# A top-k router's weighing, ranking and gathering: from a block of its own into the slots of the attention before it

## The chip, the cores and the metric

One core of one Trainium2 chip runs the whole kernel. The metric is device time in microseconds (us). The five engines are named as in the profile: PE (TensorE, with PEld for its weight loads), DVE (VectorE), ACT (ScalarE), POOL (GpSimd) and SP, which here only issues DMAs. They run side by side, each in the order of its own instruction list, and wait for each other by semaphores.

## What is computed

A decoder of two layers over 16 batches of 128 tokens with 128 features. Layer 0 is a self attention, a cross attention (both with 16 small heads of 8 features, each followed by an add and a layer norm) and a routed block; layer 1 is a wide-head attention, a small-head cross attention and a recurrence. The change touches the routed block of layer 0, which for each batch does this:

```
w      = X @ router_w + router_b             # one weight per token
chosen = the 16 tokens with the largest w, ties by position     # of 128
t      = X[chosen]                           # gathered rows
t      = t + attention(rmsnorm(t)) ; t = t + w * ffn(rmsnorm(t))  # 15 keys, masked, rope by position
X      = layernorm(X + scatter of t's rows)
```

## The kernel before

X, the activations of all 16 batches, lies in SBUF as 128 tokens by 16 batches by 128 features.

**Small-head attention** (`small_head_attention`, lines 274 to 749). Called for layer 0 with both attentions as two stages: N = 32 pairs of stage and batch. Each engine has a function `slot(t)`, called for t = -8 to 37, in which it does one step for several pairs at once: PE computes scores of pair t and shifted scores of pair t-1, values of t-2, and the output product of t-4; DVE takes the maxima of pair t in two halves (L628), splits them into three bf16 parts (L637 to L643), adds the residual of pair t-4 (L653) and takes its statistics (L667, L669), and for t+6 below 32 multiplies by the rope table (L675); POOL normalises pair t-5 into X (L701 to L708). The order of the work inside a slot is written out by hand; there is no planner. PE's second half of a slot begins with a causal mask product (L385) that waits for DVE's first maxima; the first half of the next slot comes after the transposes of the split maxima (L533) and of ON (L537). Slots 32 to 37 have no scores and drain the pipeline. SP issues the stacking DMAs of the slots and, in the even slots from 0 to 14, eight later loads.

**Routed block** (`routed_ffn`, lines 766 to 1228), a block of its own that starts when all engines have left the attention. For all batches together:
- *weigh*: X times the router row on DVE and POOL (L1029, L989), sums (L1031, L1033), plus the bias (L1036);
- *rank*: the weights are spread to 128 columns (L1039), transposed on PE (L829) into four PSUM banks, compared on DVE with the own weight for equal and for greater-or-equal (L1044, L1045), masked for ties on POOL (L994), summed (L1047, L1049) and subtracted (L1052);
- *select and gather*: one-hot matrices (L1060, L1063), then sixteen f32 products of zero-padded one-hots with X (L846) into PSUM, copied to `tokens` (L1066);
- *front of the block's attention*: transposes of the tokens (L857), mask columns (L862), qkv and router products (L874, L875), the dense mask (L880), rope tables (L852), then on DVE the mask (L1089, L1093), the scaling of qkv by the rms (L1095), the rope (L1100 to L1111, two SBUF sources each), after which the key products start on PE (L895). On POOL the rms power (L1002), the cast of a key mask that only layer 1 needs (L1000) and the scaling of X (L1007) run beside it.
- ACT scales weights at the block's start (L953 to L962) and spreads biases (L946); PE multiplies those (L836, L838).

A helper records the DVE operations `tt` and `total`, so that they have the lines L1023 and L1026 in the profile, and ACT's `out_of` has L940.

Of the kernel before, what the change touches and what calls it, by code (L numbers as in the profile page):

```python
# [27 lines left out]
MB = 4  # L28
# [93 lines left out]
def setup_small_heads(nc, ps, sb, packs, X, dram):  # L122

    S_ps, PT_ps, O_ps, M_ps = ps
    with ExitStack() as ctx:
# [8 lines left out]
        bias_spread, bias_product = sem("bias_spread"), sem("bias_product")  # L134
# [25 lines left out]
        def _(pe):  # L160
# [7 lines left out]
            pe.wait_ge(bias_spread, 1)  # L168
            nc.tensor.matmul(O_ps[:, 0:D], sb["spread"][:, 0:D], sb["a_o"][:], start=True, stop=True)\
                .then_inc(bias_product, 1)  # L170

        @block.vector
        def _(dve):
# [67 lines left out]
            for u in range(UH):  # L241
# [14 lines left out]
                .then_inc(bias_spread, 1)  # L256
            dve.wait_ge(bias_product, 1)
# [16 lines left out]
def small_head_attention(nc, name, banks, sb, X, stages, own_outputs=None, later_loads=None):  # L274
# [7 lines left out]
    steps = own_outputs is not None  # L282
# [4 lines left out]
    OT_ps, mT_ps, Y_ps = banks[:, 7, 0:2 * S], banks[:, 7, 2 * S:2 * S + S // 2].bitcast(BF16), banks[:, 7, 3 * S:4 * S]  # L287
    xT, QK, parts, rest, Vx, terms_of = sb["xT2"], sb["QK"], sb["parts"], sb["rest"], sb["Vx"], sb["stacked"]
# [35 lines left out]
    with ExitStack() as ctx:  # L324
# [4 lines left out]
        rope_prod, rope_sum, keys_masked = sem("rope_prod"), sem("rope_sum"), sem("keys_masked")  # L329
# [12 lines left out]
        if steps:  # L342
            xr_done, xr_ready, gates_done, gates_ready, terms, c_ready = (
                sem(n) for n in ("xr_done", "xr_ready", "gates_done", "gates_ready", "terms", "c_ready"))
        block = ctx.enter_context(nc.Block())
        slots_of = range(-8, N + 6)

        def has(b):
            return 0 <= b < N

# [29 lines left out]
        def _(pe):  # L380
# [58 lines left out]
            def queries_and_keys(b):  # L439
# [3 lines left out]
                after(pe, rope_prod, rope_fronts(b))  # L443
# [102 lines left out]
        def _(act):  # L546
# [32 lines left out]

            def slot(t):  # L580
# [28 lines left out]
                if has(n):  # L609
                    act.wait_ge(ont_done, n + 1)  # L610
                    after(act, out_done, n)
                    if steps and has(zx):
                        act.wait_ge(xr_done, zx + 1)
                    nc.scalar.activation(sb["ONT"][:], ONT_ps, ACT.Copy).then_inc(ont_ready, 1)
                if steps and has(zx):
                    act.wait_ge(xr_done, zx + 1)
                    nc.scalar.activation(sb["xr"][:], xr_ps, ACT.Copy).then_inc(xr_ready, 1)
                if has(t + 8) and even:
                    act.wait_ge(xt_done, (t + 8) // 2 + 1)
                    nc.scalar.activation(xT[:, (t + 8) // 2 % 3, :], xT_ps, ACT.Copy).then_inc(xt_ready, 1)  # L620
            for t in slots_of:
                slot(t)

        @block.vector
        def _(dve):
# [19 lines left out]
            def slot(t):  # L645
# [8 lines left out]
                if has(n):  # L654
# [6 lines left out]
                                            bc(sb["rden"][:], 2, HD), ALU.mult).then_inc(on_ready, 1)  # L661
                if has(t):
# [9 lines left out]
                if has(t + 6) and roped(t + 6):  # L672
                    dve.wait_ge(qk_done, front(t + 6) + 1)
                    after(dve, rope_sum, rope_fronts(t + 6))
                    nc.vector.tensor_tensor(sb["RP"][:], QK_ps, stage(t + 6)["rope"], ALU.mult).then_inc(rope_prod, 1)  # L675

# [15 lines left out]
            if steps:  # L692
                dve.wait_ge(c_ready, B + 1)

        @block.gpsimd
        def _(pool):
# [14 lines left out]
            def slot(t):  # L711
                n, v = t - 3, t - 5
                if has(v):
                    normalise(v)
                if has(n):
# [33 lines left out]
            pool.wait_ge(x_new, N)  # L749

# [15 lines left out]
def routed_ffn(nc, ps_all, sb, X, late_loaded):  # L766
# [7 lines left out]
    with ExitStack() as ctx:  # L774
        ev, nth = counted(
            nc, ctx, "ffn",
            tensor="spread_t0 spread_t1 spread_t2 spread_t3 biases gathered tables tokens_t masks_u selected_t qkv "
                   "dense_mask k0 k1 k2 k3 v0 v1 v2 v3 attended_t "
                   "projected x1n_t hidden0 hidden1 ff",
            scalar="biases_spread qkv_scaled weights_scaled biases_sb xsT u_ready selT_ready exps "  # L780
                   "attended_sb x1n_sb hidden_sb0 hidden_sb1 tanhs0 tanhs1",
            pool="weighed_late zeroed eq_masked key_mask rstd scaled_x later_biases rstd2",
            vector="weighed_early summed_early summed_late weights spread0 spread1 spread2 spread3 eq0 eq1 eq2 eq3 ge count_ge "
                   "count_eq rank factor select_padded select tokens_ready squares square_sum mean_square "
# [10 lines left out]
        scores4, upper4 = ps_all[:, 0:4, :], ps_all[:, 4:8, :]  # L795
# [6 lines left out]
        wt, sel, rank = sb["wt"], sb["sel"], sb["rank"]  # L802
        sel_flat = sel[:].rearrange("p b r -> p (b r)")
# [8 lines left out]
        def padded(t, more=0):  # L812

            return big[:, SB + t * NB * 128:SB + (t + 1) * NB * 128 + more]


# [3 lines left out]
        EARLIER, LATER = slice(0, B // 2), slice(B // 2, B)  # L820
# [3 lines left out]
        def _(pe):  # L824

            for c in range(4):
                pe.wait_ge(ev[f"spread{c}"], nth[f"spread{c}"])
                for b in range(4 * c, 4 * c + 4):
                    last = nc.tensor.transpose(banks[c][:, (b % 4) * S:(b % 4 + 1) * S],  # L829
                                               big[:, b * S:(b + 1) * S], sb["ident"][:])  # L830
                last.then_inc(ev[f"spread_t{c}"], 1)
# [966 lines left out]
```

## Time and profile before

| | us |
|---|---|
| median of 3 runs (757.16 to 762.73) | 758.04 |
| the profiled execution | 760.23 |
| its span, first to last instruction | 758.4 |
| mean granted TensorE clock, share of 2.4 GHz | 0.914 |
| PE / DVE / ACT / POOL busy, share of the span | 76% / 67% / 50% / 40% |

Layer 0's two attentions end at about 246.4 us of the span, the routed block takes from there to 341.2 us, and the rest is layer 1. A share over the whole span says little here: each of these stages has its own limit, so a stage is read from the timeline of its stretch, and in it from the idle time in square brackets and who ended it.

### The profile page before, as it was taken

How to read it: one execution, taken by the hardware profiler on the slowest of the kernel's cores; microseconds unless marked ns; L12 is line 12 of the kernel's file. 1: busy time of each engine (PE TensorE's matmuls, PEld its weight loads, DVE VectorE, ACT ScalarE, POOL GpSimd, SP SyncE). 2: the span in 40 equal slices, each digit the busy share in tenths (PEclk: the TensorE clock that was granted, in tenths of full speed). 3: DMA queues.
4: the chain of work that ended last, by engine and by line, in shares of the span. 5: the costliest groups of instructions: out<-in, count | busy, mean ns of one | idle time of the engine just before them, and what ended most of it. 6: DMA issues, size and time to landing. Idle time of an engine off the chain costs nothing. (4 is left out here: it accounts for less than half of the span.)

```text
span 758.4 us, 18640 instructions
## 1 busy us (share of the span) xinstructions
PE 573.1 (76%) x7149; PEld 457.0 (60%) x7166; DVE 507.9 (67%) x1102; ACT 382.1 (50%) x775; POOL 301.8 (40%) x502
## 2 busy tenths in 40 slices
PE   1678889898886275347899999999997487778860
PEld 1456677666553264226688788788775256667750
DVE  5468787667664939574667767777774367777637
ACT  1467666555543300113666666666663355656633
POOL 1324566455424520021344544544545424343425
PEclk9999999999999678567999999999999669999995
DMA  4455453312300000000000000000000223121001
GB/s 131 104 165 173 134 156 78 77 46 50 78 3 2 0 1 1 0 0 15 4 8 6 3 7 3 3 7 3 1 1 2 69 64 79 43 50 37 3 1 56
DMA packets 43513, 31.54 MB, mean 42 GB/s; under 512 B 2992, under 2 KB 41648, under 8 KB 42800
## 3 DMA queue, kind: packets, MB, share of 16 engines
q1 hardware_dynamic: 43008, 30.25, 15.2%
q8 instruction: 49, 0.80, 0.4%
q10 hardware_dynamic: 432, 0.29, 0.2%
q14 instruction: 24, 0.20, 0.1%
HBM read 9.56 MB, written 1.05 MB: 14 GB/s over the span
## 5 line engine op out<-in xcount | busy, mean ns | idle before, releaser
L628 DVE TENSOR_REDUCE mx<-banks 128x8 f32<-128x1024 f32 x96 | 117.4, 1223 | 85.7 <-PE banks L396 85.7
L1497 POOL TENSOR_TENSOR P<-P,rinv 128x1024 f32<-128x1024 f32 x32 | 60.7, 1898 | 94.2 <-DVE rinv L1446 94.2
L1309 PE MATMUL banks<-xT,loaded_last 128*128 128x128 f32 x512 | 69.5, 288 | 0.4 <-ACT xT L1421 0.4
L549 ACT ACTIVATE PT<-banks 128x1024 f32<-128x1024 f32 x48 | 49.3, 1027 | 34.2 <-PE banks L414 34.1
L1309 PEld LDWEIGHTS banks<-xT,loaded_last 128*128 128x128 f32 x512 | 64.2, 202 | 2.5 <-ACT xT L1421 0.7
L549 ACT ACTIVATE P<-banks 128x1024 f32<-128x1024 f32 x48 | 49.3, 1027 | 28.4 <-PE banks L414 28.4
L1378 ACT ACTIVATE PT<-banks 128x1024 f32<-128x1024 f32 x32 | 32.8, 1025 | 55.7 <-PE banks L1290 55.7
L1386 ACT ACTIVATE QW<-banks,d_qbs,d_qs 128x128 f32<-128x128 f32 x128 | 48.1, 460 | 19.3 <-PE banks L1309 19.3
L414 PE MATMUL banks<-big,minus 64*128 64x128 bf16 x768 | 56.8, 225 | 0.0
L739 POOL TENSOR_TENSOR big<-big 128x512 f32<-128x512 f32 x24 | 27.8, 1159 | 68.7 <-ACT big L570 68.3
L1442 DVE TENSOR_REDUCE rsum<-P 128x8 f32<-128x1024 f32 x32 | 39.0, 1220 | 21.4 <-ACT P L1373 21.4
L701 POOL TENSOR_TENSOR ve<-mv,eps 128x1 f32<-128x1 f32 x48 | 10.8, 224 | 100.5 <-DVE mv L669 100.5
L1282 PEld LDWEIGHTS banks<-KW,QW 64*128 64x128 f32 x512 | 31.4, 187 | 26.8 <-issue 22.9
L533 PE MATMUL banks<-identb,mxb 128*128 128x128 bf16 x48 | 10.6, 221 | 48.5 <-DVE mxb L643 48.4
L1282 PE MATMUL banks<-KW,QW 64*128 64x128 f32 x512 | 37.2, 284 | 11.8 <-DVE P L1437 11.8
L1434 DVE TENSOR_REDUCE mx<-banks 128x8 f32<-128x1024 f32 x32 | 39.1, 1222 | 9.3 <-PE banks L1282 9.3
L409 PE MATMUL banks<-KW 64*128 64x128 bf16 x544 | 41.4, 229 | 0.2
L1437 DVE TENSOR_TENSOR P<-banks,mx 128x1024 f32<-128x1024 f32 x32 | 39.2, 1225 | 2.5 <-PE banks L1290 0.6
L533 PEld LDWEIGHTS banks<-identb,mxb 128*128 128x128 bf16 x48 | 4.6, 96 | 59.5 <-issue 51.0
L414 PEld LDWEIGHTS banks<-big,minus 64*128 64x128 bf16 x768 | 39.3, 99 | 0.0
L745 POOL TENSOR_TENSOR big<-big 128x512 bf16<-128x512 f32 x24 | 27.8, 1158 | 27.2 <-ACT big L592 27.1
L1373 ACT ACTIVATE P<-P 128x1024 f32<-128x1024 f32 x32 | 34.1, 1066 | 8.4 <-DVE P L1437 8.4
(317 smaller groups left out, 1582.8 us busy)
## 6 DMA issues: line engine op xcount, KB each, us to landing
KW<-big SPq DMA_DIRECT2D x102, 128.0 KB, 2.5
VW<-big SPq DMA_DIRECT2D x42, 128.0 KB, 2.6
loaded_last<-in_last_dram SPq DMA_DIRECT2D x2, 768.0 KB, 4.9
loaded_late<-in_late_dram SPq DMA_DIRECT2D x1, 1026.0 KB, 5.8
loaded_late<-in_late_dram SPq DMA_DIRECT2D x1, 1025.5 KB, 5.4
ctx<-in_ctxT_dram SPq DMA_DIRECT2D x1, 1024.0 KB, 5.2
QW<-in_repeat_dram SPq DMA_DIRECT2D x1, 1024.0 KB, 5.1
kmask<-in_mask_BxS_ik_dram SPq DMA_DIRECT2D x1, 1024.0 KB, 5.2
```

The lines of the kernel that those rows point to most:

```text
L409: nc.tensor.matmul(T_ps[:, j, e * S:(e + 1) * S], st[rows, 4 * g + e, 1, cols], st[rows, 4 * g + e, 0, cols], start=not causal, stop=False ...
L414: last = nc.tensor.matmul(T_ps[:, j, e * S:(e + 1) * S], sb["minus"][rows, 4 * g + e, :], sb["mT"][rows, b % 2, :], start=False, stop=True ...
L549: nc.scalar.activation(probs[b % 2][:, u, :, :].rearrange("p h q -> p (h q)"), T_ps.rearrange("p a c -> p (a c)"), ACT.Exp).then_inc(exp_r ...
L628: nc.vector.tensor_reduce(sb["mx16"][:, :, 4 * g:4 * g + 4], S_ps.rearrange("p j (e k) -> p j e k", k=S), op=ALU.max, axis=AX.X).then_inc( ...
L1282: last = nc.tensor.matmul(S_ps[:, e, a * S:(a + 1) * S], sb["QW"][rows, p, HP * u + a, :], keys[rows, p, HP * u + a, :], start=True, stop= ...
L1309: last = nc.tensor.matmul(bank[:, e * S:(e + 1) * S], weight[:, pair * 128:(pair + 1) * 128], sb["xT"][:, q, :], start=True, stop=True)
L1373: nc.scalar.activation(sb["P"][:, u, :, :], sb["P"][:, u, :, :], ACT.Exp).then_inc(exp_ready, 1)
L1386: last = nc.scalar.activation(sb["QW"][:, q, pair, :], (bank_a, bank_b)[c][:, e * S:(e + 1) * S], ACT.Identity, bias=sb["d_qbs"][:, pair:p ...
L1434: nc.vector.tensor_reduce(sb["mx"][:], unit, op=ALU.max, axis=AX.X).then_inc(max_ready, 1)
L1437: nc.vector.tensor_tensor(sb["P"][:, u, :, :], unit, bc(sb["mx"][:], 2, S), ALU.subtract)\
L1442: nc.vector.tensor_reduce(sb["rsum"][:, u, :], sb["P"][:, u, :, :], op=ALU.add, axis=AX.X)\
L1497: nc.gpsimd.tensor_tensor(sb["P"][:, u, :, :], sb["P"][:, u, :, :], bc(sb["rinv"][:, u, :], 2, S), ALU.mult).then_inc(p_ready, 1)
```

## The change

The routing is done batch by batch inside the slots of layer 0's second attention (pairs 16 to 31, z = 0 to 15), and the list of slots grows by two, to t = 39. For batch z = t-21 POOL weighs X (one product, after it has normalised it), and DVE sums it at the end of the slot. One slot later PE transposes the spread weight, DVE makes both comparisons and, at the slot's end, the two sums and the one-hot. One slot after that PE makes two products with the one-hot (the gathered tokens, already transposed, and the mask columns), each 16 columns wide, at the end of its slot, and ACT copies them out. ACT's weight scaling goes to the ends of slots 20 to 25. The routed block begins with the transposes and qkv products of the gathered tokens. Zero padding, the wide comparisons and the gather products are gone. POOL casts the key mask after the rms power. Some semaphores of the setup are merged, with the same order.

```diff
 # PE, slot(t): zg = t - 6
+            def others_spread(z):
+                pe.wait_ge(weight_step, 2 * z + 2)
+                nc.tensor.transpose(others_ps, sb["wt"][:, z:z + 1].to_broadcast([S, S]), sb["ident"][:])\
+                    .then_inc(others_done, 1)
+            def chosen(z):
+                pe.wait_ge(rank_step, 2 * z + 2)
+                nc.tensor.matmul(chosen_ps[:, 0, :], X[:, z, :], sb["sel"][:, z, :], start=True, stop=True)
+                nc.tensor.matmul(chosen_ps[:, 1, :], sb["amask"][:, min(z, MB - 1), :], sb["sel"][:, z, :],
+                                 start=True, stop=True).then_inc(chosen_done, 1)
...
+                if t == N - B:
+                    after(pe, late_loaded, 16 * LATE_LOADS if routes else 0)
...
+                    if routed(t - 7):
+                        pe.wait_ge(compared, 2 * (t - 7 - (N - B)) + 2)
                     if has(n):
                         pe.wait_ge(o_ready, n + 1)
                         # ... transposes of O, ot_done
+                    if routed(zg):
+                        others_spread(zg - (N - B))
                     if has(y):
                         nc.tensor.matmul(Y_ps, sb["ONT"][:], stage(y)["o"][:], start=True, stop=True).then_inc(out_done, 1)
...
+                if routed(t - 8):
+                    pe.wait_ge(chosen_ready, t - 8 - (N - B) + 1)
                 if has(o):
...
+                if routed(t - 7):
+                    chosen(t - 7 - (N - B))           # last of the slot, behind the transpose of ON
 # ACT, slot(t)
+                    if routed(t - 7):
+                        act.wait_ge(chosen_done, t - 7 - (N - B) + 1)
                     nc.scalar.activation(sb["ONT"][:], ONT_ps, ACT.Copy).then_inc(ont_ready, 1)
...
+                if routed(t - 7):
+                    chosen_out(t - 7 - (N - B))       # one copy, 128x32
...
+                if routes:
+                    later_weights(t - (N - B + 4))    # the scalings of L953 to L962, slots 20 to 25
 # DVE, slot(t)
+                if routed(zg):
+                    comparisons(zg - (N - B))         # behind ON (L660), ahead of maxima(t, 1)
                 if has(t):
                     maxima(t, 1)
                     split_maxima(t)
...                                                   # statistics of y, rope product
+                if routed(zg):
+                    ranks(zg - (N - B))
+                if routed(t - 5):
+                    weights(t - 5 - (N - B))
+            def weights(z):
+                dve.wait_ge(weighed, z + 1)
+                nc.vector.tensor_reduce(own, sb["fg"][:], op=ALU.add, axis=AX.X).then_inc(weight_step, 1)
+                dve.wait_ge(weight_step, 2 * z + 1)
+                nc.vector.tensor_scalar(own, own, sb["c_rb"][:], None, ALU.add).then_inc(weight_step, 1)
+            def comparisons(z):
+                dve.wait_ge(others_done, z + 1)
+                nc.vector.tensor_tensor(sb["XG"][:, 0, :], others_ps, own.to_broadcast([S, S]), ALU.is_ge)...
+                nc.vector.scalar_tensor_tensor(out=sb["XG"][:, 1, :], in0=others_ps, scalar=own, in1=sb["upper"][:], ...)
+            def ranks(z):
+                nc.vector.tensor_reduce(counts, sb["XG"][:], op=ALU.add, axis=AX.X).then_inc(rank_step, 1)
+                dve.wait_ge(rank_step, 2 * z + 1)
+                nc.vector.tensor_scalar(sb["sel"][:, z, :], sb["iota"][:], counts[:, 1:2], counts[:, 0:1], ALU.add, ALU.is_equal)...
 # POOL, slot(t): v = t - 5, behind normalise(v)
+                    nc.gpsimd.tensor_tensor(sb["fg"][:], X[:, z, :], sb["c_rw_row"][:], ALU.mult).then_inc(weighed, 1)
 # routed_ffn, PE: weighing, ranking, gathering (L826 to L869) removed; it begins with
+            # transposes of chosen -> tokens_t; qkv and router products -> qkv; tables; dense_mask;
+            # transposes of sel -> selected_t; then biases (L835 to L839) behind tokens_ready, biases_spread
+            pe.wait_ge(ev["roped"], nth["roped"])
+            pe.wait_ge(ev["biases_sb"], nth["biases_sb"])
 # routed_ffn, POOL
-            # weighing, zeroing, tie masks, key mask cast (L989 to L1000)
             pool.wait_ge(ev["mean_square"], nth["mean_square"])
             # rms power (L1002)
+            nc.gpsimd.tensor_copy(key_mask, key_mask.bitcast(I32)).then_inc(ev["key_mask"], 1)
             pool.wait_ge(ev["factor"], nth["factor"])
             # scaled_x (L1007)
 # routed_ffn, DVE: L1029 to L1064 removed
+            dve.wait_ge(ev["tokens_t"], nth["tokens_t"])
             # tokens copy (L1066), squares, mean square (L1073)
+            # factor, from the counts
```

## Rows read from the trace of the kernel before

**Rows 1.** Windows: stretch, length, busy (count) PE PEld DVE ACT POOL, clock, DMA.
```profile
194.96:231.30 36.34, 30.97 (x553) 20.47 (x551) 24.10 (x61) 18.09 (x31) 12.30 (x30) 1.00 0.12 29
231.30:246.45 15.15, 8.18 (x122) 5.26 (x119) 5.18 (x24) 4.63 (x11) 7.79 (x23) 0.89 0.01 2
246.45:280.70 34.25, 15.78 (x94) 14.71 (x94) 24.23 (x38) 7.16 (x24) 15.47 (x12) 0.75 0.00 1
```
**Rows 2.** Timeline of the routed block's front: start, us, operation [idle before <-releaser].
```profile
246.93 0.21 ACT L944 ACTIVATE d_qs<-loaded_first 128x8 f32<-128x8 f32 x1 [3.76 <-PEq L324]
...
265.61 6.07 PE L846 MATMUL banks<-X,big 128*128 128x128 f32 x32 [6.55 <-DVE sel L1023]
...
271.72 0.43 DVE L1066 COPY tokens<-banks 128x256 f32<-128x256 f32 x1 [6.17 <-PE banks L846]
...
273.61 0.30 PEld L874 LDWEIGHTS banks<-loaded_late,xsT 128*128 128x128 f32 x2
...
275.37 0.69 PE L880 MATMUL banks<-sel,umask 128*128 128x128 f32 x4
...
280.73 8.33 PE L895 MATMUL banks<-roped,QW 128*128 128x256 f32 x30 [4.66 <-DVE roped L1023]
```
**Rows 3.** Timeline of DVE, slots 29 and 30, without the rope product.
```profile
217.05 1.23 DVE L628 TENSOR_REDUCE mx<-banks 128x8 f32<-128x1024 f32 x1 [0.78 <-PE banks L396]
...
219.39 0.18 DVE L669 BATCH_NORM_AGGREGATE mv<-bn 128x2 f32<-128x6 f32 x1
220.82 1.23 DVE L628 TENSOR_REDUCE mx<-banks 128x8 f32<-128x1024 f32 x1 [1.25 <-PE banks L396]
```
**Rows 4.** Timeline, slots 23 and 24, with the rope product.
```profile
174.13 0.20 PEld L502 LDWEIGHTS banks<-loaded_constants,big 128*128 128x128 f32 x2
...
180.70 1.23 DVE L628 TENSOR_REDUCE mx<-banks 128x8 f32<-128x1024 f32 x1 [0.64 <-PE banks L396]
```
**Rows 5.** Timeline of the routed block: operations of the sizes that the slots get.
```profile
272.37 0.97 PEld L862 LDWEIGHTS banks<-sel,amask 128*128 128x128 f32 x8
...
272.64 0.42 DVE L1026 TENSOR_REDUCE ss<-sq 128x2 f32<-128x256 f32 x1
```
**Rows 6.** Timeline of the last slots of the attention.
```profile
243.22 0.80 PE L506 MATMUL banks<-loaded_second,ONT 128*128 128x128 f32 x2 [0.37 <-ACT ONT L614]
...
244.06 0.29 DVE L653 TENSOR_TENSOR Y<-banks,XB 128x128 f32<-128x128 f32 x1 [1.13 <-PE banks L506]
...
244.75 0.18 DVE L669 BATCH_NORM_AGGREGATE mv<-bn 128x2 f32<-128x6 f32 x1
...
245.98 0.45 POOL L708 TENSOR_SCALAR X<-Y,nmean,rstd 128x128 f32<-128x128 f32 x1
```
**Rows 7.** Timeline, POOL and DVE side by side, in the block and in layer 1.
```profile
259.70 1.89 POOL L1000 CAST kmask<-kmask 128x2048 f32<-128x2048 int32 x1
...
273.34 0.70 POOL L1002 TENSOR_TENSOR rms<-ss,mhalf 128x2 f32<-128x2 f32 x1 [11.75 <-DVE ss L1073]
...
274.01 3.61 POOL L1007 TENSOR_TENSOR P<-X,factor 128x2048 f32<-128x2048 f32 x1
...
278.04 0.55 DVE L1100 TENSOR_TENSOR rot<-qkv,cs 128x128 f32<-128x128 f32 x1
...
663.30 0.17 DVE L639 TENSOR_TENSOR mx_left<-mx,mxb 128x16 f32<-128x16 f32 x1
663.42 1.16 POOL L739 TENSOR_TENSOR big<-big 128x512 f32<-128x512 f32 x1 [4.79 <-ACT big L570]
663.51 1.09 DVE L641 CAST mxb<-mx_left 128x16 bf16<-128x16 f32 x1
```
**Rows 8.** Windows of the routed block, columns as in the first group.
```profile
272.00:276.00 4.00, 3.88 (x25) 3.11 (x24) 2.07 (x8) 1.04 (x3) 2.66 (x2) 1.00 0.00 0
276.00:280.72 4.72, 0.06 (x1) 0.00 (x0) 4.40 (x10) 0.00 (x0) 2.66 (x4) 0.98 0.00 0
280.72:284.70 3.98, 3.97 (x11) 3.27 (x12) 0.29 (x1) 0.00 (x0) 0.00 (x0) 0.59 0.00 0
```

More of the change, by code:

```diff
@@ L344, in small_head_attention, with routed @@
                 sem(n) for n in ("xr_done", "xr_ready", "gates_done", "gates_ready", "terms", "c_ready"))
+        if routes:
+            weighed, weight_step, others_done, compared, rank_step, chosen_done, chosen_ready, scaled = (
+                sem(n) for n in ("weighed", "weight_step", "others_done", "compared", "rank_step", "chosen_done",
+                                 "chosen_ready", "scaled"))
         block = ctx.enter_context(nc.Block())
-        slots_of = range(-8, N + 6)
+        slots_of = range(-8, N + (8 if routes else 6))
         def has(b):
             return 0 <= b < N
+        def routed(b):
+            return routes and N - B <= b < N
         @block.sync
@@ L714, in slot @@
                     normalise(v)
+                if routed(v):
+                    z = v - (N - B)
+                    pool.wait_ge(x_new, v + 1)
+                    after(pool, weight_step, 2 * z)
+                    nc.gpsimd.tensor_tensor(sb["fg"][:], X[:, z, :], sb["c_rw_row"][:], ALU.mult).then_inc(weighed, 1)
                 if has(n):
@@ L839, in _ @@
                 .then_inc(ev["biases"], 1)
-            pe.wait_ge(ev["select"], nth["select"])
-            pe.wait_ge(ev["select_padded"], nth["select_padded"])
+            pe.wait_ge(ev["roped"], nth["roped"])
             pe.wait_ge(ev["biases_sb"], nth["biases_sb"])
-            for t in range(NT):
-                for e in range(NB):
-                    last = nc.tensor.matmul(banks[7][:, t * 128:(t + 1) * 128], padded(t)[:, e * 128:(e + 1) * 128],
-                                            X3[:, NB * t + e, :], start=(e == 0), stop=(e == NB - 1))
@@ L848, in _ @@
-            last.then_inc(ev["gathered"], 1)
-            pe.wait_ge(late_loaded, 16 * LATE_LOADS)
-            pe.wait_ge(ev["weights_scaled"], nth["weights_scaled"])
-            for t in range(NT):
-                last = nc.tensor.matmul(banks[5][:, t * 64:(t + 1) * 64], sel_flat[:, t * 128:(t + 1) * 128],
-                                        sb["cs_table"][:].rearrange("p m c -> p (m c)"), start=True, stop=True)
-            last.then_inc(ev["tables"], 1)
-            pe.wait_ge(ev["tokens_ready"], nth["tokens_ready"])
@@ L856, in _ @@
-            for t in range(NT):
-                last = nc.tensor.transpose(banks[6][:, t * 128:(t + 1) * 128], sb["tokens"][:, t, :], sb["ident"][:])
-            last.then_inc(ev["tokens_t"], 1)
-            for m in range(MB):
-                end = B if m == MB - 1 else m + 1
-                last = nc.tensor.matmul(banks[4][:, m * TOP:end * TOP], sb["amask"][:, m, :],
-                                        sel_flat[:, m * TOP:end * TOP], start=True, stop=True)
-            last.then_inc(ev["masks_u"], 1)
@@ L865, in _ @@
-            pe.wait_ge(ev["ge"], nth["ge"])
-            for t in range(NT):
-                last = nc.tensor.transpose(banks[0][:, t * 128:(t + 1) * 128], sel_flat[:, t * 128:(t + 1) * 128],
-                                           sb["ident"][:])
-            last.then_inc(ev["selected_t"], 1)
-            pe.wait_ge(ev["xsT"], nth["xsT"])
-            for t in range(NT):
-                tile = sb["xsT"][:, t * 128:(t + 1) * 128]
-                nc.tensor.matmul(banks[1 + t][:, 0:3 * D], tile, sb["c_qkv"][:], start=True, stop=True)
-                last = nc.tensor.matmul(banks[3][:, t:t + 1], tile, sb["c_rw"][:], start=True, stop=True)
@@ L876, in _ @@
-            last.then_inc(ev["qkv"], 1)
-            pe.wait_ge(ev["u_ready"], nth["u_ready"])
-            pe.wait_ge(ev["xsT"], nth["xsT"])
-            for t in range(NT):
-                last = nc.tensor.matmul(banks[6][:, t * 128:(t + 1) * 128], sb["umask"][:, t * 128:(t + 1) * 128],
-                                        sel_flat[:, t * 128:(t + 1) * 128], start=True, stop=True)
-            last.then_inc(ev["dense_mask"], 1)
-            pe.wait_ge(ev["roped"], nth["roped"])
-            pe.wait_ge(ev["selT_ready"], nth["selT_ready"])
@@ L1074, in _ @@
                 .then_inc(ev["mean_square"], 1)
+            nc.vector.tensor_scalar(sb["factor"][:], sb["counts"][:, :, 0], KC + 0.5, 1.0, ALU.is_gt, ALU.add)\
+                .then_inc(ev["factor"], 1)
             dve.wait_ge(ev["tables"], nth["tables"])
```

184 lines of the change are left out of this document (89 added, 95 removed).

## The prediction

> **What bounds the kernel now.** I read the busy time by stretch first, then the timeline of the routed block's front, then that of the slots that would take the work over.
>
> The front of the routed block lasts 34.25 us, and no engine fills it: DVE is busy for 24.23 us, PE for 15.78, POOL for 15.47 [rows 1]. It is one chain. PE stands idle for 6.55 us before the gather because DVE is still ranking, then DVE for 6.17 us before the token copy because PE gathers, then PE for 4.66 us before the key products because DVE scales and ropes [rows 2]. From the block's first instruction (246.93, called F below) to the key products (280.73) it takes 33.8 us. Whatever leaves this chain is gained in full, if it comes back nowhere else.
>
> The slots are a loop of DVE and PE. DVE is busy 24.10 of 36.34 us, PE 30.97 [rows 1]. DVE's gaps lie in two places: 0.78 us ahead of the second maxima, and 1.25 us between the statistics and the next slot's first maxima; both end with PE's scores [rows 3]. In slots up to 25, which also have the rope product, the second gap is 0.64 us [rows 4]. So DVE has room for about 2 us a slot in the right places, and PE, which ends both gaps, has none where it runs without a pause. The drain of the pipeline (15.15 us) is a chain again, with DVE busy for 5.18 us and PE for 8.18 [rows 1].
>
> **The change, part by part.**
>
> *The front (gain).* In the new block PE transposes the gathered tokens first. Its last product in the drain took 0.80 us for two passes [rows 6], and the loads of two transposes take 0.20 us at the full clock [rows 4]; I allow 0.8 us, doubled clock time and latency included. DVE's copy (0.43 [rows 2]), square, sum (0.42 [rows 5]) and a small operation (0.18, as in [rows 3]) with gaps end at F+2.4. Then POOL: power 0.70, key mask cast 1.89, scaling of X 3.61 [rows 7], together 6.2, so POOL is busy to about F+8.65. PE's qkv, router and mask products took from 273.61 to 276.06, or 2.45 us [rows 2], at the full clock [rows 8]; at half clock they are 4.9, and with the rope tables, which now come between, they end between F+3.6 and F+6.2. I take F+5.2. From the mask (276.06) to the first rope product (278.04) DVE needed 2 us, so the rope is ready to start at F+7.2.
>
> There it meets POOL. A small cast of DVE that began while POOL's 1.16 us operation ran took 1.09 us instead of the 0.17 of its neighbour, to the very end of POOL's; and the first rope product took 0.55 us beside POOL [rows 7], against the 0.28 us that I estimate from Y, of the same size [rows 6]. So I hold the rope until F+8.65. The GPSIMD Engine Reference of the Trainium skill (section Specifications) says that POOL shares its SBUF interfaces with VectorE and contends with instructions that have two SBUF inputs; the rope products have two. By that rule the hold is real, by a free rope the key products would start 1.45 us earlier.
> From its first product's start to the key products the rope took 2.69 us, 0.27 of it held. With the two bias additions of POOL in between (0.3) the key products start at F+8.65+2.4+0.3 = F+11.35. **Front: 33.8 - 11.35 = 22.45 us less.**
>
> *The clock of the key products (gain).* Before, PE did nothing for 4.7 us ahead of them; the granted clock was 0.98 over that stretch and 0.59 in the 3.98 us after it [rows 8]: they began at 1.2 GHz. In the new block the bias products (about 2.4 us for 18 passes, by the 0.12 us of a load in [rows 5]) come later and keep PE at work to F+8, which leaves 3.3 us of idling. I take it that the clock stays at 2.4 GHz: 3.98 x (1 - 0.59) = **1.6 us less**; the other end is 0.
>
> *The slots (cost).* PE's two narrow products stand between the maxima's transpose and the next scores, on the loop. No row shows them; the nearest is the same mask product, 8 loads in 0.97 us [rows 5], so 4 loads are 0.48 us; the low end, if they cost no more than four loads of a transpose, is 0.40, and if the narrow moving side halves them, 0.24. I take 0.48. They stand in slots 23 to 30 ahead of a full slot: 8 x 0.48 = 3.8. The weight's transpose is half of 0.20 us [rows 4], in the six slots (22 to 26, 28) in which PE has no pause: 0.6. DVE's two comparisons (0.29 each, as Y in [rows 6]) fit into the 0.78 us gap. The two sums and two small operations (0.42 + 0.2 + 0.28 + 0.2, hardly overlapping: 1.05) fit into 1.25 us, and into 0.64 + 0.48 in the slots with the rope, by a hair. **Slots: 4.4 us more.** If DVE's gaps did not cover, each slot would take up to 1.6 us more.
>
> *The drain (cost).* Here DVE's order binds. The output product of the last pair waited for nothing but ON's copy (243.22 [rows 6]). Now the transpose of batch 13's weight stands in front of it on PE, and that weight is summed at the end of DVE's slot 34, behind Y of pair 30, ON, comparisons, statistics and ranks. I follow the delays: 0.4 from slot 31's products, 0.5 and 0.1 each in slots 32 and 33, so Y of pair 30 comes 1.6 us later, at 243.3, and the weight is done 2.7 us behind that (Y, reciprocal and ON 0.8, comparisons 0.4, statistics 0.5, ranks and sum 1.0); the output product starts at 246.2, 2.95 us late. From the last Y (244.06) to F were 2.87 us. Now follow comparisons (0.6), statistics (0.4; Y to aggregate is 0.69 in [rows 6]), ranks and sum (1.1), then twice transpose 0.4, comparisons 0.5, ranks and sum 1.1 (the second without the sum, 0.6), two products at half clock 0.85, ACT's copy 0.3, the block's end 0.5: 7.3 us, 4.4 more. **Drain: 2.95 + 4.4 = 7.35 us more.**
>
> *At nothing.* POOL's weighing is as long as its other 128x128 operations (0.45 [rows 6]) and POOL is busy a third of the slots [rows 1]; were it late, the sum that waits for it would hold DVE and the next maxima behind it for as long. ACT's scaling and its 128x32 copy fall in ACT's half idle slots [rows 1]; uncovered they would add their own length, 0.2 to 0.7 us, in six slots. ON's copy on ACT now waits for the narrow products; it is needed only in the next slot, and in the drain, where I counted it. No DMA is added or moved; PE's wait for late loads stands at slot 16, behind the last load's issue in slot 14. The setup's merged semaphores keep their order.
>
> **Sum:** -22.45 - 1.6 + 4.4 + 7.35 = -12.3 us. The profiled execution took 760.23 us (span 758.4), which becomes 747.9; it stands 2.2 above the median of 758.04, from which I get 745.7, so **746**.
>
> **The bounds.** Low: no hold of the rope (-1.45) and narrow products at 0.24 (-2 in the slots, -1 in the drain) give 741.3. High: no clock gain (+1.6), PE at half clock to the mask (+1), and end-of-slot work held behind POOL (+4.8, next) give 753.1, or 755 with transposes and semaphores each a little dearer.
>
> **Rivals.**
> 1. *DVE's end-of-slot work is held by POOL* (0.22). In slots 22 to 25 it falls beside POOL's normalising and weighing, 0.45 us each [rows 6]; held for both, less 0.07 of room, it adds 0.85 x 4 = 3.4, and in the drain 0.45 three times, 1.4. Without the clock's gain as well: 746 + 4.8 + 1.6 = 752.4. For it: the cast of 1.09 us [rows 7]. Against: the sums read one tensor. Advanced Engine Details and Errata of the Trainium skill (section VectorE Performance Modes) lets two-port VectorE instructions and GpSimd block each other, and by its conditions the one-hot could be such an instruction.
> 2. *The gaps are no room* (0.07, slower). If the comparisons' wait for PE and the end-of-slot sums each stand on the loop, a slot gets 0.48 + 0.1 + 0.58 + 1.05 + 0.9 = 3.1 us, nine of them 28; with the drain 35.3 against a gain of 24: about 769. It decides from (24 - 7.35) / 9 = 1.85 us a slot. Against it: both gaps end with PE, not with DVE's own work [rows 3].
> 3. *Cheaper than counted* (0.13): the low bounds, 741.5.
> 4. *The routing isn't overlapped but strung out behind the attention* (0.05): one scratch tile per step, so each batch waits for the one before; if the drain kept 24 us of it, the time is 758. Against: a batch's three steps lie in three slots, and each scratch is free a slot later.
> My forecast has 0.53.
>
> **How the numbers follow.** Within 1% (7.6 us) no change can be told, so faster means below 750.5, slower above 765.6. Faster: forecast 0.50, cheap case 0.13, a third of rival 1: 0.70. The same: 0.03 of the forecast, the rest of rival 1, most of rival 4: 0.22. Slower: 0.08. The range 741 to 755 holds the forecast, rivals 1 and 3.
>
> **What would show it.** From the block's first instruction to the key products some 11 us; the first rope product lasting until POOL's scaling of X ends; the key products' first four us at a clock near 1. Slots 23 to 30 about 0.5 us longer each, with idle time of DVE still ended by PE; maxima that begin right behind DVE's small operations would speak for rival 1 or 2. Between the last Y and the block some 7 us. It is wrong if slots grow by over 1.2 us or the drain by over 10.

## The result, and the profile after

The changed kernel takes 751.05 us in the median of 4 runs (747.9 to 751.79), the kernel before 757.73 in 4 runs on that chip. The ratio of the runs is 0.9889 with a 95% interval of 0.986 to 0.9919: so the gain is clear of the noise, but small. The prediction had set 1% as the least that it would call faster, below 750.5; the median of 751.05 lies just on the other side, in what it had called the same. 746 was predicted, with a range of 741 to 755.

Between the two profiled executions (758.4 and 748.5 us of span) the time moved like this. Each figure is the difference of two starts in the timelines; "first maxima" are DVE's of a slot's first half, F is the routed block's first instruction.

| stretch, us | before | changed |
|---|---|---|
| start to first maxima of slot 21 | 159.55 | 159.05 |
| first maxima of slot 21 to those of slot 31 | 67.74 | 71.25 |
| slot 31 to last Y | 16.77 | 19.67 |
| last Y to F | 2.87 | 8.56 |
| F to key products | 33.80 | 11.26 |
| key products to masked scores | 13.28 | 13.96 |
| masked scores to the end | 464.39 | 464.75 |

So 22.5 us left the front, and 12.8 came back: 3.5 in the slots, 8.6 in the drain, 0.7 in the key products. The first and the last row are no work of the change: over the kernels below they lie between 157.7 and 162.7 and between 460.7 and 465.4 and follow no edit, while the stretches between them repeat to 0.04 us in two executions of the changed kernel. For effects of 1 or 2 us these are the better measure, and I read each experiment by them first.

The front, from the timeline of the changed kernel (start, us, operation, idle time and its releaser):

```profile
258.53 0.21 ACT L1015 ACTIVATE d_qs<-loaded_first 128x8 f32<-128x8 f32 x1 [0.55 <-PEq L327]
...
259.25 0.42 DVE L1077 COPY tokens<-banks 128x256 f32<-128x256 f32 x1 [2.65 <-PE banks L927]
...
263.39 3.61 POOL L1053 TENSOR_TENSOR P<-X,factor 128x2048 f32<-128x2048 f32 x1
...
265.29 0.39 PE L953 MATMUL banks<-loaded_late,fT 128*128 128x128 f32 x2
...
265.79 1.35 DVE L1113 TENSOR_TENSOR rot<-qkv,cs 128x128 f32<-128x128 f32 x1
267.06 0.54 DVE L1115 TENSOR_TENSOR rot<-qkv,cs 128x128 f32<-128x128 f32 x1
...
269.79 9.80 PE L966 MATMUL banks<-roped,QW 128*128 128x256 f32 x30 [4.11 <-DVE roped L1069]
...
273.68 1.29 DVE L1132 TENSOR_TENSOR big<-banks,roped 128x512 f32<-128x512 f32 x2 [3.94 <-PE banks L966]
```

The first rope product lasts until POOL's scaling of X ends (263.39 + 3.61 = 267.00), as predicted, and the key products start 11.26 us behind F. But PE had been idle for 4.11 us by then, and the windows of that stretch (length, then busy time of PE, PEld, DVE, ACT, POOL, then the clock) show the same fall to 1.2 GHz as before [rows 8]:

```profile
265.50:269.80 4.30, 0.19 (x3) 0.01 (x1) 4.10 (x8) 0.45 (x2) 2.63 (x4) 0.93 0.00 0
269.80:273.70 3.90, 3.90 (x9) 3.15 (x10) 0.02 (x1) 0.00 (x0) 0.00 (x0) 0.50 0.00 0
```

The windows that answer to [rows 1] show what the slots and the drain took on: DVE from 24.1 to 32.4 us and from 5.2 to 16.1.

```profile
194.00:232.99 38.99, 34.29 (x562) 23.25 (x564) 32.43 (x98) 19.32 (x42) 16.09 (x39) 1.00 0.12 29
232.99:257.40 24.41, 15.02 (x205) 12.14 (x199) 16.10 (x63) 6.55 (x18) 10.06 (x28) 0.82 0.01 2
257.40:269.80 12.40, 7.49 (x41) 6.00 (x41) 8.06 (x19) 3.86 (x14) 7.26 (x6) 0.78 0.00 1
```

In a slot without the rope product, DVE's two gaps have shrunk from 0.78 and 1.25 us [rows 3] to 0.31 and 0.55, and PE still ends both. On PE the two narrow products (L501, L502) now stand ahead of the next causal mask (L398). Timeline of slots 29 and 30:

```profile
219.34 1.23 DVE L696 TENSOR_REDUCE mx<-banks 128x8 f32<-128x1024 f32 x1 [0.31 <-PE banks L409]
...
221.60 0.31 PEld L501 LDWEIGHTS banks<-sel,X 128*128 128x128 f32 x2
...
221.83 0.30 PEld L502 LDWEIGHTS banks<-sel,amask 128*128 128x128 f32 x2
...
221.97 0.21 PEld L398 LDWEIGHTS banks<-causal,identb 128*128 128x128 bf16 x2
...
223.47 1.23 DVE L696 TENSOR_REDUCE mx<-banks 128x8 f32<-128x1024 f32 x1 [0.55 <-PE banks L409]
```

From 221.60 to 221.97 is 0.37 us; the slots from 27 to 30 grew by 0.35 to 0.46 us each.

In the drain, the weight's transpose (L496) waits for DVE's sum the last three times, and the last output product, whose Y is at 249.97, stands behind the first of these waits:

```profile
249.06 0.45 PE L496 MATMUL banks<-loaded_constants,wt 128*128 128x128 f32 x1 [1.33 <-DVE wt L756]
...
252.38 0.45 PE L496 MATMUL banks<-loaded_constants,wt 128*128 128x128 f32 x1 [1.79 <-DVE wt L756]
...
254.78 0.45 PE L496 MATMUL banks<-loaded_constants,wt 128*128 128x128 f32 x1 [1.27 <-DVE wt L756]
...
256.75 0.58 PE L501 MATMUL banks<-sel,X 128*128 128x16 f32 x2 [0.74 <-DVE sel L773]
```

### The profile page after: what moved, and what is told of

It reads as the page before. It is cut to its first block and busy times, and to the rows that moved or that the text cites. A ratio compares the mean times of both kernels' runs of the same rounds, so it can differ in the third digit from the quotient of the medians.

```text
span 748.5 us, 18854 instructions
## 1 busy us (share of the span) xinstructions
PE 574.2 (77%) x7190; PEld 458.8 (61%) x7190; DVE 514.9 (69%) x1179; ACT 384.6 (51%) x789; POOL 300.7 (40%) x512
```

## The experiments

All start from the changed kernel. In the table are the stretches of each profiled execution, the median, and the ratio to the kernel before on the same chip.

| kernel | slots 21 to 31 | to last Y | to key products | to masked scores | median | ratio (95%) |
|---|---|---|---|---|---|---|
| c0, the changed kernel again | 71.25 | 19.67 | 19.84 | 13.94 | 750.45 | 0.9877 (0.9852 to 0.9903) |
| e1 | 70.40 | 19.27 | 19.45 | 11.69 | 745.5 | 0.9801 (0.9748 to 0.9855) |
| e2 | 71.24 | 19.29 | 19.00 | 11.70 | 748.25 | 0.9831 (0.9773 to 0.9889) |
| e3 | 71.25 | 19.66 | 18.78 | 11.69 | 743.34 | 0.9796 (0.9738 to 0.9854) |
| e4 | 71.25 | 19.68 | 19.83 | 11.69 | 745.04 | 0.9799 (0.9748 to 0.985) |
| e5 | 70.62 | 18.81 | 19.93 | 13.14 | 745.32 | 0.9813 (0.9777 to 0.9849) |
| e6 | 71.25 | 19.67 | 19.49 | 11.69 | 747.93 | 0.9826 (0.9789 to 0.9863) |
| e7 | 71.26 | 19.32 | 18.89 | 13.48 | 748.84 | 0.9868 (0.9831 to 0.9905) |
| e8 | 71.36 | 19.71 | 19.84 | 13.88 | 750.69 | 0.9882 (0.9841 to 0.9923) |
| e9 | 69.86 | 17.91 | 18.04 | 11.69 | 742.49 | 0.978 (0.9749 to 0.9811) |
| e10 | 69.86 | 18.26 | 18.48 | 11.69 | 742.38 | 0.9792 (0.9764 to 0.9821) |
| e11 | 69.85 | 17.90 | 18.73 | 11.59 | 742.99 | 0.9802 (0.9758 to 0.9845) |

Medians and stretches go together only roughly: against c0, e3's median is 7.1 us lower and its four stretches together 3.3, e4's 5.4 and 2.25, e2's 2.2 and 3.5. One execution of each kernel is traced; where the rest lies is open.

**e4, PE kept busy ahead of the key products.**

```diff
+            for c in range(4):
+                nc.tensor.matmul(banks[4], sb["ident"][:], X[:, 4 * c:4 * c + 4, :].rearrange("p b d -> p (b d)"),
+                                 start=True, stop=True)
             pe.wait_ge(ev["roped"], nth["roped"])
```

> Four f32 products of 512 columns, into a bank that nobody reads, fill PE's idle 4.1 us ahead of the key products (an addition that computes nothing used). Theory (the key products lose time because the clock falls in that pause): granted clock 1.00 instead of 0.50 in their first 3.9 us, DVE's first wait for them 2 us instead of 3.94, total about -2 us. Rival (DVE's own products bound that stretch): the clock stays up and the masked scores come no earlier, total 0; if the products last longer than the pause, up to 1 us slower.

The windows ahead of the key products and behind their start:

```profile
267.10:271.20 4.10, 3.44 (x9) 1.18 (x7) 3.96 (x8) 0.45 (x2) 2.50 (x4) 1.00 0.00 0
271.20:275.20 4.00, 3.93 (x18) 3.49 (x19) 1.81 (x4) 0.00 (x0) 0.00 (x0) 1.00 0.01 4
```

The clock stays at 1.00, DVE's first wait is 2.16 us instead of 3.94, and the stretch to the masked scores 2.25 us shorter; no other stretch moves. The clock's fall costs 2.25 us, and it comes from PE's pause.

**e3, the rope without POOL.**

```diff
-            pool.wait_ge(ev["factor"], nth["factor"])
+            pool.wait_ge(ev["roped"], nth["roped"])
             nc.gpsimd.tensor_tensor(P3, X3, bc(sb["factor"][:], 2, D), ALU.mult).then_inc(ev["scaled_x"], 1)
```

> POOL's scaling of X (3.61 us) and the bias additions behind it start only when the rope is done. Theory (POOL holds the rope): the first rope product takes 0.3 us instead of 1.35, the next two 0.3 instead of 0.54, and the key products start 1.4 to 1.7 us earlier. Then PE has been idle for some 2.6 us instead of 4.1, and since the granted clock fell about 3.5 us after PE's last product, the key products start at 2.4 GHz: DVE's first wait for them about 2 us instead of 3.94. Total -3 to -3.6 us, or -1.5 if the clock falls all the same. Rival (the rope products have that length by themselves): rope as long as before, total 0 or slower, as the scaling comes later.

```profile
266.65 0.29 DVE L1113 TENSOR_TENSOR rot<-qkv,cs 128x128 f32<-128x128 f32 x1
...
269.10 3.61 POOL L1053 TENSOR_TENSOR P<-X,factor 128x2048 f32<-128x2048 f32 x1 [5.35 <-DVE roped L1069]
...
271.17 1.29 DVE L1132 TENSOR_TENSOR big<-banks,roped 128x512 f32<-128x512 f32 x2 [2.16 <-PE banks L966]
```

The rope products take 0.29 us each (1.35, 0.54, 0.54 and 0.28 before the edit), from the first to the key products 2.42 us pass instead of 4.03, and the clock stays up. The scaling now lies where DVE waits for the key products anyway. The key products came only 1.06 us earlier, since the rope started 0.56 later: PE's first products ran at 1.2 GHz for longer in this execution. Together 3.3 us, as expected. That the rope is held, and by POOL, is shown. That the edit alone keeps the clock up is not: the late rise also pushed PE's last product back, so that PE's pause was only 2.02 us, and in e1 and e2 below, which leave the front alone, the clock stayed up too. With the rise as in the changed kernel's first trace I estimate a pause of 2.5 us: there the last bias product ends 15.71 us behind the last Y and the rope starts 15.82 behind it, and 2.42 us follow here.

**e1, the narrow products ahead of the value products.**

```diff
                 if routed(t - 8):
                     pe.wait_ge(chosen_ready, t - 8 - (N - B) + 1)
+                if routed(t - 7):
+                    chosen(t - 7 - (N - B))
                 if has(o):
...
-                if routed(t - 7):                  # at the slot's end
-                    chosen(t - 7 - (N - B))
```

> PE's two narrow products of a slot move from the slot's end to ahead of the value products, where a later wait (the split maxima) hides them. Theory (PE's chain sets the slots without the rope product, the products stand on it with 0.36 us each): first maxima of slots 26 to 31 come 0.3 to 0.36 us closer together, about 1.8 to 2.2 us less by slot 31, and in the drain at most 0.5 us more; total about -2 us. Slots 23 to 25, where DVE has no idle time ahead of its first maxima, stay as long as they are. Rival (DVE's added work sets all the slots): no slot gets shorter, total 0.

Slots 24 to 30 shrank by 0.1 to 0.2 us each, not 0.36: 0.85 us over the stretch, where 1.8 to 2.2 were expected. The timeline of PE in a slot shows who came next. The maxima's transpose (L568) is as early as it could be, but ON's (L572) now waits for ACT's copy of O, which is late because the values are:

```profile
220.41 0.22 PE L568 MATMUL banks<-identb,mxb 128*128 128x128 bf16 x1 [0.25 <-DVE mxb L711]
...
220.67 0.14 PEld L572 LDWEIGHTS banks<-loaded_constants,ON 128*128 128x128 f32 x1 [0.19 <-ACT big L665]
```

So PE sets these slots, and this place was not free. In this execution the clock also stayed up ahead of the key products, which makes their stretch 2.25 us shorter, and so it did in e2, although neither edit touches the front. At the block's start it had risen later, 7.6 and 5.6 us behind the token copy instead of 3.1 in c0; PE's first products ran longer at 1.2 GHz, and the pause that was left was 1.62 us (2.94 in e2). What an edit did shows in its own stretch only.

**e5, the narrow products behind the output product**, in the middle of the slot (the same lines, put behind `out_done`, with the wait for `chosen_ready` ahead of them).

> PE's two narrow products go behind the output product in the middle of the slot, where PE waits 0.36 us for DVE's first maxima, instead of to the slot's end. The place tried before kept 0.26 of the 0.36 us, since the copy of O then came late for the transpose of ON. Theory (PE's chain sets the slots, and this place is free in slots 27 and 29 to 31): first maxima 6.47 to 6.55 us apart in these slots as in the kernel before the change, slots 26 and 28 up to 0.36 longer; 1.6 to 2.2 us less by slot 31. Rival (DVE's added work sets them): 6.8 us apart or more, total under 1 us less.

```profile
217.49 0.38 PE L502 MATMUL banks<-sel,amask 128*128 128x16 f32 x2
...
217.71 0.59 PE L398 MATMUL banks<-causal,identb 128*128 128x512 bf16 x2
```

The first maxima of slots 27 to 31 are 6.64, 6.47, 7.01, 6.48 and 6.48 us behind those ahead of them (6.92, 6.82, 6.93, 6.83, 6.83 in c0; 6.46 or 6.47 before the change): in slots 27, 29 and 30 the products cost nothing here. Slot 23, which has no pause there, lost 0.45, so the stretch gained only 0.63, and the drain 0.86. The theory holds in the slots where PE has its pause; the sum is smaller than expected.

**e8, the weight's sum ahead of the second maxima.**

```diff
+                if has(t) and routed(t - 5):
+                    weights(t - 5 - (N - B))
                 if has(t):
                     maxima(t, 1)
...
-                if routed(t - 5):
+                if not has(t) and routed(t - 5):
                     weights(t - 5 - (N - B))
```

> DVE sums the weight ahead of the second maxima instead of at the slot's end (two instructions, some 0.4 us on DVE). Theory (slots 22 to 25, which also have the rope product, are set by DVE, whose first maxima come there without idle time, while it is idle for 0.3 to 0.4 us ahead of the second): the first maxima of slots 23, 25 and 26 come 0.2 to 0.4 us closer to the ones before (7.82, 7.82 and 7.37 us in the changed kernel), those of slots 27 to 31 within 0.1; 0.6 to 1.1 us less by slot 31. Rival (the end of the slot was room, ahead of the second maxima there is none): 0.1 us more in each slot from 22 on, about 1 us slower.

The theory fell, but for slot 22. That slot got 0.37 us shorter, as expected, and slot 23 longer by the same; slots 24 and 25 stayed at 7.82 and 7.37. The first maxima of slot 25, in c0 without idle time, now show this (row of e8, from the timeline of DVE):

```profile
190.04 1.23 DVE L696 TENSOR_REDUCE mx<-banks 128x8 f32<-128x1024 f32 x1 [0.35 <-PE banks L409]
```

In slots 24 and 25 DVE was relieved, and waits 0.35 us for PE instead. The missing idle time in c0 had meant a tie there, not that DVE set the slot.

**e2, another order of DVE in the drain.** In slots without scores: statistics, then the weight's sum (in slot 36 behind the comparisons), comparisons, ranks.

```diff
-                if routed(zg):
+                late = routes and not has(t)
+                if routed(zg) and not late:
                     comparisons(zg - (N - B))
...                                            # statistics of y
+                if late and t < N + 4 and routed(t - 5):
+                    weights(t - 5 - (N - B))
+                if late and routed(zg):
+                    comparisons(zg - (N - B))
+                if late and t >= N + 4 and routed(t - 5):
+                    weights(t - 5 - (N - B))
                 if routed(zg):
                     ranks(zg - (N - B))
-                if routed(t - 5):
+                if not late and routed(t - 5):
                     weights(t - 5 - (N - B))
```

> In the slots without scores DVE takes the statistics first and sums the weight ahead of the ranks. Theory (the drain's 8.6 us are DVE's order: three transposes of a weight waited 1.33, 1.79 and 1.27 us for it): the last Y comes 0.6 to 1 us earlier, and from the last Y to the block's first instruction it takes about 7.3 us instead of 8.56; total -1.5 to -2.3 us. Rival (the drain is bound by POOL's normalising and by latencies, whatever DVE's order): under 0.5 us less.

```profile
251.31 0.48 PE L496 MATMUL banks<-loaded_constants,wt 128*128 128x128 f32 x1 [0.45 <-ACT ONT L676]
```

The wait of 1.33 us for the sum is gone; what ends it now is ON's copy. The last Y came 0.38 us earlier (0.6 to 1 expected), from it to F it took 7.72 instead of 8.56: 1.2 us together, a little under the range. The order costs this much of the 8.6; of the rest, e7 shows about 1 us to be the clock's, and what remains no run divides.

**e6, the scaling of the weights back at the block's start** (all nine ACT instructions, the two of the qkv weights first, PE waiting for them ahead of the qkv products).

```diff
-                if routes:
-                    later_weights(t - (N - B + 4))
...
+            pe.wait_ge(ev["weights_scaled"], nth["weights_scaled"])
```

> Undoes one part of the change: ACT scales the weights at the routed block's start again and not in the slots. Theory (its place in the slots costs nothing, and in the block only the scaling of the qkv weights stands ahead of PE's products): slots as long as in the changed kernel to 0.1 us, the qkv products 0.3 to 0.8 us later, total 0 to +0.8 us. Rival (the scaling moved off the front is a part of the gain): the key products 2 us later or more.

Slots and drain stay as they were to 0.01 us. The qkv products start 0.56 us later, yet the key products come 0.35 us earlier. POOL and DVE in the timeline say why:

```profile
267.01 3.61 POOL L1064 TENSOR_TENSOR P<-X,factor 128x2048 f32<-128x2048 f32 x1
...
270.64 0.29 DVE L1124 TENSOR_TENSOR rot<-qkv,cs 128x128 f32<-128x128 f32 x1
```

The rope starts when POOL's scaling (to 270.62) is just done. So moving this scaling into the slots gained nothing up to the key products, and the rival falls; with the later front PE's pause was 1.10 us and the clock stayed up.

**e7, PE kept warm in the drain.**

```diff
+                if routes and t >= N + 2:        # the slot's end
+                    for _ in range(2 if t < N + 6 else 1 if t == N + 6 else 0):
+                        nc.tensor.matmul(banks[:, 0, 0:2 * S], sb["ident"][:], X[:, 0:2, :].rearrange("p b d -> p (b d)"),
+                                         start=True, stop=True)
```

> One or two f32 products of 256 columns per slot, into a bank that nobody reads, fill PE's waits in the last slots of the attention, from slot 34 on (an addition that computes nothing used). Theory (PE is idle so often there that its clock falls, and the block's first products run at 1.2 GHz for it): granted clock 1.00 through drain and front, the qkv products done about 2 us sooner than in the changed kernel; drain 0.5 to 1 us shorter; but the rope stays held by POOL until about 8.4 us after the block's first instruction, so the front itself gains nothing, total -0.5 to -1 us. Rival (the added products stand in the way of the weight's transposes): drain up to 2 us longer.

```profile
264.05 3.61 POOL L1057 TENSOR_TENSOR P<-X,factor 128x2048 f32<-128x2048 f32 x1
...
264.86 2.94 DVE L1117 TENSOR_TENSOR rot<-qkv,cs 128x128 f32<-128x128 f32 x1
...
270.45 5.84 PE L970 MATMUL banks<-roped,QW 128*128 128x256 f32 x16 [5.72 <-DVE roped L1073]
```

The clock is 1.00 through drain and front, and the qkv products end 2.4 us sooner after the last Y. The drain gains 1.3 us (0.35 and 0.95), and the front nothing: from the token copy to the key products 10.54 us, as in c0. The rope started earlier and one product of 128 by 128 then lasted 2.94 us, to 267.80, where POOL's scaling ends at 267.66. Whatever makes PE or DVE faster here waits for POOL.

**c0, the changed kernel again.**

> The changed kernel once more, as a yardstick on this chip. In the runs so far the granted clock rose to 2.4 GHz between 3.7 and 8.3 us after the routed block's first instruction, although the work ahead of it was the same. Theory (the clock's rise moves from execution to execution, and with it the key products' first wait, 3.94 or 2.16 us): executions lie in two groups some 2 to 3 us apart, about 748 and 751. Rival (each kernel has its own fixed place of the rise): one group near 751, and the trace shows a key products' wait of 3.94 us again.

The theory fell, as far as these runs show: one group, 749.08 to 752.2 in 6 runs, and the trace shows the clock's rise, the rope (1.37 us) and the key products' wait (3.94) as the first time.

**e9, three edits together**: the narrow products as in e5 in slots 26, 27 and from 29, as in e1 in 23, 24, 25 and 28; the order of e2; the wait of e3.

> Three edits together, without added products: the narrow products in the middle of slots 26, 27 and 29 on, and ahead of the value products in 23 to 25 and 28; DVE's drain order with the statistics first; POOL's scaling of X behind the rope. Theory (each acts on another stretch, so the gains of the traces add up): slots 21 to 31 69.6 us (71.25 in the changed kernel), slot 31 to last Y 18.5 to 18.8 (19.67), last Y to token copy 8.4 (9.30), to the key products 9.5 (10.5), to the masked scores 11.7 (13.9): about -7 us against the changed kernel. Rival (one gain uses up another, as the later wait then binds): -4 us or less.

Against c0: slots -1.39, to the last Y -1.76, to the key products -1.80, to the masked scores -2.25, together -7.2 us; the gains add up, and the drain gained more than the sum of e2 and e5 there. By the stretches it is the shortest version found, at 742.49 us, 2.2% below the kernel before (0.978, 0.9749 to 0.9811).

**e10 and e11, e9 with added products**: one of 256 columns in each of slots 34 to 38 (e11: two in 34 and 35), and two of 512 ahead of the wait for the rope.

> The same three edits and added products that keep PE busy: one of 256 columns in each of slots 34 to 38, and two of 512 columns ahead of the wait for the rope (they compute nothing that is used). Theory (with the rope free of POOL, PE's clock becomes the limit of the front): token copy to the key products 7.5 us instead of about 9.5, the last slots 0.5 us shorter, so 2 to 2.5 us faster than without the added products. Rival (DVE's chain sets the front, or one product a slot doesn't keep the clock up): within 0.5 us of the kernel without them.

> The last kernel with two added products of 256 columns in slots 34 and 35 and one in 36 to 38, instead of one in each (they compute nothing that is used). With one, the clock fell all the same, and each stood in the way: 0.35 us to the last Y, 0.9 us to the token copy. Theory (PE's clock is the limit of the front once the rope is free of POOL): the clock stays at 2.4 GHz, last Y to token copy 8.2 to 8.6 us (9.49), token copy to key products about 7.4 (8.99), 2.5 to 3 us faster than with one product a slot and about 2 faster than without any. Rival (waits too short for added products, so that they only cost): slower than without any by 0.5 us or more, with the clock at 0.50 when the block begins.

Both miss. Windows of the drain and the front in e10, then of the drain in e11:

```profile
244.80:258.50 13.70, 12.88 (x40) 9.17 (x41) 7.29 (x26) 3.63 (x14) 4.21 (x9) 0.50 0.00 0
246.00:248.00 2.00, 2.00 (x6) 1.11 (x6) 1.82 (x8) 0.20 (x1) 1.11 (x4) 0.50 0.00 0
```

```profile
252.00:254.00 2.00, 1.39 (x8) 1.05 (x8) 1.38 (x5) 0.20 (x1) 0.00 (x0) 0.84 0.00 0
254.00:256.00 2.00, 1.77 (x6) 1.05 (x5) 0.00 (x0) 0.20 (x1) 0.00 (x0) 0.50 0.00 0
```

In e10 the clock is down for 13.70 us, although PE is busy for 12.88 of them by the profile; in e11 it falls 3.4 us ahead of the token copy. From slot 31 to the masked scores e10 needs 0.8 us more than e9, e11 0.6. The medians don't tell the three apart.

## Why the prediction held, and where it failed

- **Front: right.** 11.35 us predicted, 11.26 measured, and by the mechanism named: the rope held until POOL's scaling ended (e3, e7). The first rope product, with two inputs from SBUF, took 1.35 us beside POOL's scaling and 0.29 without it in e3, while the scaling of qkv, with one input from PSUM, took 0.94 us beside POOL's scaling in the changed kernel and 0.95 with POOL idle in e3. The GPSIMD Engine Reference of the Trainium skill (section Specifications) names two SBUF inputs as a condition of that contention; the trace agrees.
- **Clock of the key products: wrong.** The step that failed is "keep PE at work to F+8, which leaves 3.3 us of idling". PE's last bias product ended 7.15 us behind F (265.29 + 0.39), the pause was 4.11 us, and the clock fell in it: instead of 1.6 us less, 0.7 more, a miss of 2.3 us. F+8 did not follow from the prediction's own terms: 18 passes of 0.12 us are 2.2 us, which behind F+5.2 end at F+7.4 and leave some 4 us. And that 3.3 us would not be too long was a choice: the one pause in its rows, 4.66 us [rows 2], had ended at the lower clock. e4 shows that the fall is the cause, and that not falling was worth 2.25.
- **Drain: right in kind, some terms too small.** The last Y came 2.90 us late (predicted 2.95), on the path foreseen: the output product stood behind a transpose that waited for batch 13's weight. From it to F 8.56 against 7.3. The mis-sized terms, from the timeline: each of the two handovers of a weight through PE to DVE's next comparison took 0.64 us, not 0.4; the last two products with their handover 1.19, not 0.85; all ran at 1.2 GHz. That makes 0.8 of the 1.26; the remainder is spread over DVE's steps.
- **Slots: right in mechanism, 0.9 us too dear.** 4.4 predicted, 3.51 measured. A pair of narrow products cost 0.36 us (c0 against e5), not 0.48. They were to lengthen slots 23 to 30 alike; slot 23 grew by only 0.11 us, and slot 22, which has none, by 0.48. That DVE's added work "fits" holds for the slots without the rope, by e5. Of those with it, it did not fit in slot 22, where moving the sum took 0.37 us off (e8), but slot 23 then took them back, so that relieving DVE gained nothing in all. Which of PE's steps binds slots 24 and 25, which grew by 0.46 and 0.47 us, no run settles.
- **At nothing: right** for ACT's scaling (e6) and for POOL's weighing, which no maxima waited for.
- **Rivals.** End-of-slot work held behind POOL didn't come. In slots 22 to 25 the one-hot took 0.29 or 0.30 us and the sum 0.28 beside POOL's normalising, as beside an idle POOL in the drain (0.29 and 0.28). The one-hot began 0.07 us ahead of the normalising, which then took 0.47 us (0.45 in later slots); how it fares when POOL's operation is already running, these slots do not show. Advanced Engine Details and Errata of the Trainium skill (section VectorE Performance Modes) lists tensor_scalar, the one-hot's kind of instruction, among those with a two-port mode, which can block GpSimd or be blocked by it. No such blocking shows in these slots. "The gaps are no room" (1.85 us a slot) and "strung out" did not come either: no slot grew by more than 0.48. Of the cheap case, the free rope did not come, and the narrow products lay between its 0.24 us and the 0.48 taken.
- **From span to median: wrong by 2.7 us.** I took the profiled execution's surplus of 2.2 us over the median as lasting; after the change the profiled one lies 0.5 below. With the terms' misses (2.3 + 1.25 - 0.9 and smaller ones) that is the 5 us between 746 and 751. The slots' 0.9 us went the other way and hid as much of the misses.

## What to carry to other kernels

Work that leaves a serial stretch for a pipelined loop is paid for in the loop's drain, where nothing covers it: 3.5 of the 12.1 us that loop and drain took back were in ten full slots, 8.6 in the drain. Before calling an engine the limit because its idle time is gone, relieve it once: e8's DVE was tied with PE, and e1's freed PE met ACT. A long instruction of POOL belongs where DVE waits for PE, not beside DVE's products of two SBUF tensors: one wait moved (e3) brought the key products 1.06 us forward, and 3.3 us with the clock that stayed up in that execution.

## What the runs showed of the hardware

- A DVE product with two inputs from SBUF that began while POOL's scaling of X (3.61 us) ran lasted to that instruction's end: 0.29 us became 1.35 and, begun earlier, 2.94.
- Ahead of the key products the clock had fallen after pauses of PE of 4.04, 4.11, 4.13, 4.18 and 5.72 us, and stayed up after 0.72 to 2.94 us, in twelve traces. In five of the seven in which it stayed up it had also risen late at the block's start, 5.1 to 7.9 us behind the token copy; where it had risen after 3.0 to 3.3 us it stayed up only with added products in the pause (e4, e10). Without added products these runs do not tell the short pause from the late rise.
- The clock's rise at the block's start is no fixed distance behind the same work: 3.0 to 3.1 us after the token copy in both traces of the changed kernel and in e4, 5.3 in e3, which differs from them only behind that point. Why is open.
- Added products did not always keep the clock up, nor did a busy PE bring it back soon: in e10 it stood at 0.50 for 13.70 us, 12.88 of them busy. In e7 it stayed at 1.00 throughout the drain. Why is open.
